# Graph network kernel: VectorE's x1 tile right behind the four scalings, the pooled scaling between the last statistics, ScalarE's copy with an immediate one

**Profile.** The page is one execution under the profiler, slowest core; times in us unless marked ns, Lnnn a source line. Parts: engine busy times, 40 slices in busy tenths (PEclk is TensorE's granted clock), DMA queues, the critical chain, the costliest instruction groups (busy, mean ns, idle before and its releaser), DMA issues. The chain is left out here.

```text
span 1001.7 us, 18559 instructions
## 1 busy us (share of the span) xinstructions
PE 821.0 (82%) x4588; PEld 589.6 (59%) x4588; DVE 802.6 (80%) x2823; ACT 622.5 (62%) x2862; POOL 662.4 (66%) x702
## 2 busy tenths in 40 slices
PE   5889999999999999999997777674687887888790
PEld 3677777777777777777786666463343433443340
DVE  6989999999999999999997677553377774776891
ACT  4799999999999999999996555555001111111121
POOL 2667777777777777777756646466756666667544
PEclk9899999999999999999999898987789898888895
DMA  4466575655655556556552122241466676666640
GB/s 114 127 220 216 189 224 196 202 196 192 203 193 192 191 193 202 201 199 202 199 183 88 63 61 69 72 187 41 139 246 238 234 242 229 209 217 249 204 157 28
DMA packets 88575, 175.46 MB, mean 175 GB/s; under 512 B 16715, under 2 KB 34023, under 8 KB 82198
## 3 DMA queue, kind: packets, MB, share of 16 engines
q1 hardware_dynamic: 71286, 144.02, 42.5%
q0 software_dynamic: 15744, 29.71, 9.9%
q10 hardware_dynamic: 1440, 0.56, 0.2%
HBM read 105.88 MB, written 70.88 MB: 176 GB/s over the span
## 5 line engine op out<-in xcount | busy, mean ns | idle before, releaser
L704 ACT ACTIVATE junk<-ps 128x128 bf16<-128x128 f32 x884 | 234.8, 295 | 48.0 <-remote 18.1
L656 PE MATMUL ps<-agg_all,w_cen 128*128 128x512 f32 (+1 forms) x400 | 197.0, 648 | 38.9 <-DVE agg_all L1177 26.4
L704 ACT ACTIVATION_READ_ACCUMULATOR junk<-ps 128x1 f32 x884 | 196.6, 227 | 0.0
L436 POOL TENSOR_TENSOR work<-work,vec_raw 128x512 f32<-128x512 f32 x98 | 124.4, 1269 | 87.0 <-DVE work L1078 86.3
L551 PE MATMUL ps<-w_cen,xT 128*128 128x128 f32 x984 | 164.2, 300 | 0.0
L656 PEld LDWEIGHTS ps<-agg_all,w_cen 128*128 128x128 f32 x400 | 82.1, 211 | 138.0 <-issue 137.7
L806 ACT ACTIVATE st<-st 128x4 f32<-128x4 f32 x25 | 5.1, 206 | 235.2 <-issue 122.3
L551 PEld LDWEIGHTS ps<-w_cen,xT 128*128 128x128 f32 x984 | 133.3, 201 | 29.9 <-issue 29.9
L406 POOL DMA_INDIRECT x_table<-agg_all,scat_i x98 | 102.3, 1044 | 73.2 <-ACT agg_all L744 32.2
L1177 DVE TENSOR_TENSOR agg_all<-coefs,ps 128x1024 f32<-128x1024 f32 x98 | 117.4, 1209 | 39.4 <-PE ps L642 19.6
L524 PE MATMUL ps<-w_cen,work 128*128 128x128 f32 x984 | 137.0, 284 | 2.0 <-ACT y_root L730 1.5
(11 more groups left out here) (139 smaller groups left out, 1445.8 us busy)
## 6 DMA issues: line engine op xcount, KB each, us to landing
coefs<-coef_line SPq DMA_DIRECT2D x49, 1024.0 KB
rows<-in_x SPq DMA_DIRECT2D x97, 256.0 KB
x_table<-work SPq DMA_DIRECT2D x97, 256.0 KB
out_rows<-outb SPq DMA_DIRECT2D x97, 256.0 KB
x_dst_table<-x_dst SPq DMA_DIRECT2D x98, 64.0 KB
rows<-x_dst_table SPq DMA_DIRECT2D x24, 256.0 KB
same_prev<-mask_line SPq DMA_DIRECT2D x7, 224.0 KB, 4.2
x_dst<-in_x,dst_i POOLq DMA_INDIRECT x98
```

The lines of the kernel that those rows point to most:

```text
L436: pool.tensor_tensor(h, h, vec_raw[:, BET_F:BET_F + 1, :].broadcast_to([P, CH, D]), ALU.add).then_inc(S["pool_b"], 1)
L656: last = pe.matmul(MT[b][:, 0:n * D], w_cen[:, W_BASE + m, :], prod[:, b, m, 0:n, :].rearrange("p t d -> p (t d)"), start=(m == 0), stop=( ...
L704: last = nc.scalar.activation(junk[:, kind * CH + m, :], bank[:, cols(m, m + 1)], ACT.Square, accum_out=power[:, b, 1, TOP + kind * CH + m ...
```

**Starting point.**

| what | before |
|---|---|
| median of the runs | 920.42 us |
| profiled execution, span | 1001.7 us |
| VectorE busy, 250 to 350 us | 95.38 us of 100 |
| ScalarE busy, 250 to 350 us | 95.86 us of 100 |
| TensorE busy, 250 to 350 us | 92.12 us of 100 |
| GpSimd busy, 250 to 350 us | 73.89 us of 100 |
| granted clock there | 1.00 |
| ScalarE's copy of 640 columns (L765), mean, 100 to 500 us | 752 ns |
| VectorE's statistics of one tile (L1017), mean | 271 ns |

**Task.**

```python
# x: 50000 x 128 f32; src, dst (sorted), edge_type, edge_weight: 12500 edges
e = x[src] * (1.0 + softplus(coeff_raw) * edge_weight[:, None])
pooled = relu(layer_norm(e @ pool_w + pool_b, ln_pool_g, ln_pool_b))
aggregate = maximum(segment_max(pooled, dst, 50000), 0.0)
h = relu(layer_norm(concatenate([x, aggregate]) @ final_w + final_b, ln_final_g, ln_final_b))
x1 = layernorm(x + h)
# second layer: relational mean over edges of x1[src], 8 bases, plus root weight and bias
feat = concatenate([(agg / maximum(deg, 1)).reshape(50000, -1), x1])
out = layernorm(x1 + feat @ weight.reshape(-1, 128) + bias)
```

**Modification.** In the dense steps VectorE's order becomes: scan before the second statistics, the four scalings without the pooled one ahead, the x1 tile right behind them, then the third statistics, the scaling of `pooled`, the fourth statistics and the output of the second layer. In the edge steps the order stays. On ScalarE the copy of the turned x1 takes its one as an immediate instead of from a tile with one value per partition.

```diff
--- before.py
+++ after.py
@@ -709,8 +709,7 @@
                     if is_group(c, 5):
                         act.wait_ge(S["pe_c"], s - 4)
                         need(act, S["pe_d"], s - 6)
-                        nc.scalar.activation(x1T[:, 1 - b, :, :].rearrange("p c d -> p (c d)"), VT, ACT.Identity,
-                                             bias=one[:, 0:1]).then_inc(S["act_c"], 1)
+                        nc.scalar.add(x1T[:, 1 - b, :, :].rearrange("p c d -> p (c d)"), VT, 1.0).then_inc(S["act_c"], 1)
 
                 def roots():
                     if 2 <= c <= GROUPS + 3:
@@ -1022,12 +1021,17 @@
                         dve.wait_ge(S["dve_m"], min(s - 4, GROUPS))
                     first = moments(RES, TOP, 1 - b)
                     read_at = own.count
-                if fresh:
-                    if is_dense(c, 3):
-                        dve.wait_ge(S["pool_b"], s - 2)
-                    h = hn[:, (c - 3) % SLOTS, :, :].rearrange("p c d -> p (c d)")
-                    dve.scalar_tensor_tensor(h, h, 0.0, rows[:, (c - 3) % SLOTS, 0:CH, :].rearrange("p c d -> p (c d)"),
-                                             ALU.max, ALU.add).then_inc(S["dve_v"], 1)
+
+                def residual():
+                    if fresh:
+                        if is_dense(c, 3):
+                            dve.wait_ge(S["pool_b"], s - 2)
+                        h = hn[:, (c - 3) % SLOTS, :, :].rearrange("p c d -> p (c d)")
+                        dve.scalar_tensor_tensor(h, h, 0.0,
+                                                 rows[:, (c - 3) % SLOTS, 0:CH, :].rearrange("p c d -> p (c d)"),
+                                                 ALU.max, ALU.add).then_inc(S["dve_v"], 1)
+
+                residual()
                 if stats:
                     own.need(first)
                     spread_at = spread(RES, TOP)
@@ -1068,11 +1072,13 @@
                         dve.scalar_tensor_tensor(st[:, 3, TOP:TOP + CH], power[:, 1 - b, 0, RES:TOP], -0.5, st[:, 7, RES:TOP],
                                                  ALU.mult, ALU.mult).then_inc(S["dve_m"], 1)
 
-                def scaled():
+                def pooled_scaled():
                     if is_tile(c, 2):
                         need(dve, S["pe_cp"], s - LATE - 3)
                         dve.scalar_tensor_tensor(pooled[:, b, :], HE, st[:, 7, EDG:EDG + 1],
                                                  vec_raw[:, GAM_P, :], ALU.mult, ALU.mult).then_inc(S["dve_te"], 1)
+
+                def scaled():
                     if is_group(c, 2):
                         for m in range(CH):
                             last = dve.scalar_tensor_tensor(hn[:, (c - 2) % SLOTS, m, :], H[b][:, cols(m, m + 1)],
@@ -1125,14 +1131,15 @@
                     residual_ready()
                     stats_of(0)
                     inverses(at)
+                    scanned()
                     stats_of(1)
-                    scanned()
                     means()
                     scaled()
+                    first_layer()
                     stats_of(2)
+                    pooled_scaled()
                     stats_of(3)
                     dense_out()
-                    first_layer()
                     edge_beta_added()
                 else:
                     residual_ready()
```

**Predicted.** The prediction took a loop through the later pooled scaling to bound the dense step: 5.05 us, about 5.11 with unevenness against 5.08, so 0.03 us more in 93 steps, 3 us. It expected 923 us, between 907 and 937.

**Outcome.** The edit saved 1.1% of the run time.

The changed kernel takes 910.93 us in the median of 4 runs (909.91 to 912.28), the kernel before 920.85 (920.28 to 921.81): ratio 0.9885, 95% interval 0.9863 to 0.9906. It is 9.9 us faster.

What follows compares the result with a forecast made beforehand.

Steps and rivals of the forecast that it cites:

- VectorE's tile saves 0.25 us: VectorE's x1 tile, 594 ns under GpSimd's addition and 346 at least, should start ahead of it right behind the scalings, saving 0.25 us.
- The copy saves 0.12 us: ScalarE's copy takes 763 ns, one of 640 columns without a bias tile 752; estimated saving 0.12 us a dense step.
- Alone these would take a step to about 4.75 us: The savings on VectorE's x1 tile and ScalarE's copy, without the cost of the later pooled scaling: dense step about 4.75 us.
- The pooled scaling closes a loop: In each dense step: pooled scaling, four small matmul pairs, ScalarE's square, copies or VectorE's variance and reciprocal, root, scalings, pooled scaling.
- by it a step takes 4.92 + 0.25 - 0.12 = 5.05 us: Dense step set by the loop: 4.92 us, plus 0.25 of the move not covered, less 0.12 for ScalarE's copy.
- Two slacks: 1.14 us before TensorE turns the pooled scaling's result and 0.11 more before ScalarE's square, set against the pooled scaling's delay.
- 1.5 us of delay: Pooled scaling comes later by four scalings (1.03 us), the x1 tile (0.26) and one statistics (0.2).
- the strongest way to the other side: Copies between square and root hold 0.2 us of slack counted as work; the loop is no bound, 4.9 us steps give 906 us.
- About 5.11 with the unevenness, against 5.08: Some of the unevenness lifting 4.92 to 5.08 us brings the loop's 5.05 to about 5.11: 0.03 us more in 93 steps.

**Why the prediction was wrong.**

Forecast were 923 us, in a range from 907 to 937, and slower as the likeliest; measured were 910.93 us, faster by 1.15%. The time lies in the range and on the other side.

**The main cause.** In the kernel before VectorE sets the dense step at 4.91 us: its row idles 0.13 us a step, nearly all of it between two instructions that depend on each other. Its x1 tile falls under GpSimd's addition and is held to its end, 594 ns in place of 344. The new order frees that 0.25 us a step. By itself this gains nothing (with ScalarE's copy put back to the tile of ones the changed kernel took 920.73 us), because a second loop of nearly the same length stands behind it: pooled scaling, TensorE's turn of it and matmul into HE, ScalarE's square, its two copies and root, VectorE's means, scalings and pooled scaling. With the old copy this loop takes 4.90 us. The immediate in the copy takes 0.09 us out of it, 4.81 us, and that is the gain: 0.10 us in 97 steps, 9.6 us in the profiles, 9.9 in the times. The copy by itself gains nothing either (920.76 us with the kernel before and the immediate), since VectorE still needs its 4.91. With the pooled scaling put back ahead of the four scalings the step falls to 4.71 us and the kernel to 899.43 us: that this loop bounds the changed kernel is shown, not argued. There VectorE's own round sets the step again.

**"VectorE's tile saves 0.25 us" was right**: 594 ns to 344, 0.25 us. It starts 0.17 us ahead of the addition. The page "SBUF — State Buffer" of the Trainium skill (section "SBUF: two separate sides") says that a VectorE instruction with two inputs in SBUF and a GpSimd instruction that reads SBUF exclude each other, and the one that starts first is served whole. This case's traces agree for the tile: held behind the addition, 0.15 us past its end, and free when ahead of it. Of the other way round the addition's row shows little: it starts 0.17 us before the tile's end and takes 1.30 us in place of 1.27.

**"The copy saves 0.12 us" was near**: the step fell by the 0.09 us that the next instruction starts sooner, and the copy's row by the same 0.09 us (701 ns to 611) between the two kernels that differ in the copy alone. The Trainium skill's page "ScalarE: Activation LUTs" (section "What ACT_TABLE_LOAD costs") gives about 93 ns for each per-partition operand; 0.58 against 0.49 us here agrees. "Alone these would take a step to about 4.75 us" was near too: 4.71 us with the pooled scaling left ahead.

**"The pooled scaling closes a loop" was right, and "by it a step takes 4.92 + 0.25 - 0.12 = 5.05 us" is the step that failed.** The loop exists, and TensorE waits 0.31 us in it in every step. But its slack was undercounted. Two slacks were taken, ahead of TensorE's turn of `pooled` and ahead of ScalarE's square, 1.25 us in all, against 1.5 us of delay. The third leg, from that square to the next means, was taken at its length of before, 2.05 us. It held slack, as ScalarE's root and VectorE's means stood behind VectorE's full order there: with the new order and the old copy it is 1.67 us, 0.38 less, and 1.58 with the immediate. So all of the 0.25 us was covered, and the loop with the old copy came to 4.90 and not 5.17 us. The prediction named this as the strongest way to the other side, with 0.2 us of slack between square and root. That slack was there (from the copy's start to the root's start 0.81 us before and 0.58 with the new order and the same copy, 0.23 less), and 0.15 us more stood between root and means (0.41 to 0.25); neither went into the sum.

**"About 5.11 with the unevenness, against 5.08"** compared with a mean that was no property of the kernel: a second profile has 4.99 us a step before. After the change the unevenness is 0.08 us (4.89 against 4.81), as it was (4.99 against 4.91). The two errors partly cancel, and that is luck: the step came out 0.22 us too long, 21 us in 97 steps, and the step of before 0.09 us, 9 us in them, which leaves the 12 us between 923 and 911.

**What to carry to other kernels.**

- A loop across engines is summed leg by leg from the start of one instruction to the start of the next, and each leg is checked for slack: an instruction that starts where its engine has just become free may be late for that reason alone. A leg's length in the old trace holds waiting as well as work: the one of 2.05 us shrank by 0.38 us with the same copies and the same root in it.
- Two bounds within 0.01 us of each other (4.91 and 4.90) make every single remedy look worthless: here each half of the change gained nothing and both gained 9.9 us. Then try them together, and try the next one too: the changed kernel with the pooled scaling put first gained another 11.5 us (910.93 to 899.43).
- An operation can be taken out of another engine's way by moving it or by filling the time ahead of it. Move what nobody waits for: the pooled scaling opened TensorE's chain, and the x1 tile didn't have to come early. With the tile back at the end of the step and the pooled scaling ahead of it, which wasn't held by the addition (0.33 us), the tile took 0.34 us and the kernel 901.39 us.

**What the runs showed of the hardware.**

GpSimd's issue of an indirect DMA can be held by VectorE as well. Four rows of the timeline after: the issue for `x_dst` takes 1.04 us when it starts 0.12 us ahead of VectorE's residual (both inputs in SBUF, 0.68 us), and 1.64 us when it starts 0.03 us ahead of it.

```profile
200.50 1.04 POOL L406 DMA_INDIRECT x_dst<-in_x,dst_i  x1
...
200.62 0.68 DVE L1030 SCALAR_TENSOR_TENSOR work<-work,rows 128x512 f32<-128x512 f32 x1
...
205.31 1.64 POOL L406 DMA_INDIRECT x_dst<-in_x,dst_i  x1 [0.15 <-issue]
...
205.34 0.69 DVE L1030 SCALAR_TENSOR_TENSOR work<-work,rows 128x512 f32<-128x512 f32 x1
```

In the second case it ends 0.92 us behind the residual's end. With the pooled scaling ahead of the four scalings it starts 0.11 us behind the residual's start, takes 1.49 us and ends 0.91 us behind its end. Over the dense steps of all these kernels an issue that starts from 0.03 us ahead of the residual to 0.5 us behind it ends 0.91 to 0.93 us behind its end, however late it started. Two that started 0.01 and 0.02 us ahead took 1.03 and 1.04 us, so what decides within some hundredths of a microsecond stays open. Its median rose from 1042 to 1644 ns with the change and GpSimd's busy time from 74.38 to 89.80 us in 100; that GpSimd set no step is an argument from its row, and no run takes this rise away by itself; the kernel of 899.43 us has the issues at 1.49 us too.

ScalarE's busy share misled: 98.64 us of 100 before, and making its work shorter gained nothing. A row can cover waiting. In the changed kernel the square of HE starts 0.32 us behind the start of the instruction ahead of it and 0.09 with the pooled scaling ahead, in the median, while the row shows 0.06 us of idle time and none; the copy of 640 columns has means of 683, 734 and 841 ns in three of these kernels. By the distances between starts ScalarE's own round with the immediate is about 4.58 us, an estimate: 4.81 less 0.23 before the square in the changed kernel, and 4.71 less 0.13 before the root with the pooled scaling ahead.
